# State-space layer and quantized FFN on eight cores: first loads ahead of the role's reading, w1 in quarter tiles, blocks 7 and 8 in a new order

### What does this kernel compute?

```python
# x: (4, 8192, 1024); layer norm over the last axis, without weights
def attn(x, W_in, W_out, ...):            # N = 64 states
    u = einsum('bld,nd->bln', x, W_in)
    h = h * Abar + u_t * Bbar             # a scan over the 8192 tokens
    return einsum('bln,dn->bld', h * C, W_out)

def quant_weight(w):                      # ternary weights
    s = clip(mean(abs(w)), 1e-5)
    return clip(round(w / s), -1, 1) * s
def quant_act(x):                         # per token, 8 bits
    scale = 127 / clip(max(abs(x), -1), 1e-5)
    return clip(round(x * scale), -128, 127) / scale
def ffn(x, w1, w2):                       # w1: (4096, 1024), w2: (1024, 4096)
    h = gelu(quant_act(x) @ quant_weight(w1).T, approximate=False)
    return quant_act(h) @ quant_weight(w2).T

x = x + attn(layernorm(x), ...)
x = x + ffn(layernorm(x), w1, w2)
```

### What was edited?

Loads. `pcol`, the first two blocks, `winT`, `woutT` and the first w1 tile are issued before SyncE reads its role, by both kinds of core, and GpSimd's constants are made before it reads its own. w1 and w2 lie in DRAM as four contiguous quarters per tile; w1 is loaded by quarters on SyncE's queue. On the odd core every second chunk from 17 on is followed by a quarter tile; the remaining quarters follow the last chunk. w2 too is issued by SyncE, no longer by GpSimd, one DMA per tile of rows of 4 KB. The odd core takes the sums of absolutes of w1's tiles 0 and 1 inside its prefix (after chunks 10 and 26).

Order of the work. `mm1` of block 8 follows that of block 7 directly; then comes `mm2(6)`, where `mm2(6)`, most of `mm1(8)` and `mm2(7)` stood. The first pair is no longer a special case: like the others it ends with two second products (of blocks 7 and 8) and prepares blocks 11 and 12. The two passes of `k2round(7)` are split around Gelus of block 8. `fin`, `stats`, `scan` and the stores follow suit.

```diff
-                   ("w1t", (NWT, 128, 4096)), ("w2t", (NWT, 128, 4096)),
+                   ("w1t", (NWT, 4, 128, 1024)), ("w2t", (NWT, 4, 128, 1024)),
...
+        def load_w1(sp, i, p):
+            sp.dma_start(out=wtile[i][:, p * 1024:(p + 1) * 1024],
+                         in_=dr["w1t"][i, p]).then_inc(S[f"w{i}"], 16)
...
             if later:
                 sp.dma_start(out=prow, in_=dr["prow"][:, :]).then_inc(S["par"], 16)
-                for c in range(FIRST):
+                part = 4
+                for c in range(2, FIRST):
                     if c >= RING:
                         sp.wait_ge(S["pG"], c - RING + 1)
                     sp.dma_start(out=xr[c % RING], in_=dr["xh"][c]).then_inc(S[f"xr{c % RING}"], 16)
...
+                    if c >= RING and c % 2:
+                        load_w1(sp, part // 4, part % 4)
+                        part += 1
+                for i in range(2):
+                    sp.dma_start(out=xbe[i], in_=dr["xo"][i]).then_inc(S[f"xe{i}"], 16)
+                for p in range(part, 4 * NWT):
+                    if p == 24:
+                        sp.wait_ge(S["pG"], RING + 4)
+                    elif p == 28:
+                        sp.wait_ge(S["pG"], RING + 8)
+                    load_w1(sp, p // 4, p % 4)
             else:
...
+                for p in range(4, 4 * NWT):
+                    load_w1(sp, p // 4, p % 4)
+            for i in range(NWT):
+                sp.wait_ge(S["q1"], i + 1)
+                sp.dma_start(out=wtile[i].rearrange("p (q c) -> p q c", q=4),
+                             in_=dr["w2t"][i].rearrange("q p c -> p q c")).then_inc(S[f"w{i}"], 16)
...
         @block.sync
         def _(sp):
+            sp.dma_start(out=pcol, in_=dr["pcol"][:, :]).then_inc(S["par"], 16)
+            for c in range(2):
+                sp.dma_start(out=xpl[c], in_=dr["xh"][c]).then_inc(S[f"xe{c}"], 16)
+            sp.dma_start(out=winT_f, in_=dr["winT"][:, :]).then_inc(S["wtl"], 16)
+            sp.dma_start(out=wout_f, in_=dr["woutT"][:, :]).then_inc(S["wol"], 16)
+            for p in range(4):
+                load_w1(sp, 0, p)
             role = sp.value_load(role_d[0:1, 0:1])
...
@@ ScalarE, prefix
+                    if c == 10:
+                        absum(0, 4096, wab, "abs1", 1)
+                    elif c == 26:
+                        absum(1, 4096, wab, "abs1", 1)
@@ ScalarE, blocks 7 and 8
+            for gi in range(4):
+                gelu(7, gi)
+            xnorm(10)
+            for gi in range(4, 8):
+                gelu(7, gi)
             gelu(8, 0)
             gelu(8, 1)
+            hbf(10)
             gelu(8, 2)
-            hbf(11)
             gelu(8, 3)
-            xnorm(12)
+            k2scaled(7)
             for gi in range(4, 8):
                 gelu(8, gi)
+            xnorm(11)
+            k2int(7)
             k2round(8)
@@ VectorE, blocks 7 and 8
             mix(9)
+            scan(10)
             hmax(7, 2)
             hmax(7, 3)
             hscale(7)
-            scan(10)
+            stats(11)
+            hmax(8, 0)
+            hmax(8, 1)
             mix(10)
-            fin(6)
-            scan(11)
-            stats(12)
-            hmax(8, 0)
-            wdiff3(0)
-            hmax(8, 1)
-            wdiff3(1)
-            mix(11)
             hmax(8, 2)
             hmax(8, 3)
             hscale(8)
             xsums(0)
+            wdiff3(0)
+            wdiff3(1)
@@ TensorE, blocks 7 and 8
             mm1(7, 4, 8)
             mmu(10)
-            mm2(6, 0, 16)
+            mm1(8, 0, 4)
             mmy(10)
-            mm2(6, 16, 32)
-            mm1(8, 0, 2)
-            mmu(11)
-            mm1(8, 2, 6)
-            mmy(11)
-            mm1(8, 6, 8)
-            mm2(7)
+            mm1(8, 4, 8)
+            mm2(6)
@@ TensorE, the pairs
-                late = PAIR0 - 1 if q == 0 else c0 - 2
-                nxt = (c0 + 2, c1 + 2) if q > 0 else (c1 + 2, own)
+                late = c0 - 2
+                nxt = (c0 + 2, c1 + 2)
...
                 mm2(late, 16, 32)
-                if q > 0:
-                    mm2(c1 - 2)
+                mm2(c1 - 2)
```

More of the change, by code:

```diff
@@ L64, in build_nc @@
     xr = [at(96 + 4 * j, D) for j in range(8)] + [at(160 + 4 * j, D) for j in range(9)]
+    xpl = [at(150 + 4 * j, D) for j in range(2)]
     win_f = at(128, D, F32, 64)
@@ L191, in wait_kT, with wait_xb, first_half, wait_xh @@
                 eng.wait_ge(S[f"kT{c % 2}"], 16 * (c // 2))
-        def wait_xb(eng, c):
+        def wait_xb(eng, c, later):
+            if c < 2:
+                eng.wait_ge(S[f"xe{c}"], 32 if later else 16)
+            else:
+                eng.wait_ge(S[f"xl{c}" if c < NX else f"xm{c % NX}"], 16 * max(1, c // NX))
+        def first_half(c):
+            return xpl[c] if c < 2 else xr[c % RING]
+        def wait_xh(eng, c):
             if c < 2:
@@ L255, in sync_program @@
             tk2(1)
+            txn(3)
             tk1(2)
-            txn(3)
+            txn(4)
             tk1(3)
-            txn(4)
             txn(5)
@@ L275, in sync_program @@
             tk1(9)
+            tk2(7)
             txn(11)
-            tk2(7)
-            txn(12)
-            load(13)
             tk1(10)
@@ L283, in sync_program @@
                 c0, c1 = PAIR0 + 2 * q, PAIR0 + 2 * q + 1
-                if q > 0:
[L285 to L289, removed]
+                load(c0 + 4)
+                if c1 + 2 < own:
+                    txn(c1 + 2)
                 if c0 + 4 < own:
@@ L315, in gpsimd_program @@
             if later:
[L316 to L332, removed]
                 for c in range(FIRST):
@@ L337, in gpsimd_program @@
                     g.tensor_tensor(inv[c % 4], ve[c % 4], nhalf, ALU.pow).then_inc(S["pinv"], 1)
[L338 to L343, removed]
             def inv1(c):
@@ L373, in gpsimd_program @@
             inv2_(1)
-            for i in range(NWT):
-                g.wait_ge(S["q1"], i + 1)
-                g.dma_start(out=wtile[i], in_=dr["w2t"][i]).then_inc(S[f"w{i}"], 16)
             load(2)
@@ L384, in gpsimd_program @@
             inv1(3)
+            inv2_(2)
             inv1(4)
@@ L392, in gpsimd_program @@
             inv2_(5)
-            for b in range(4, 8):
+            for b in range(4, 7):
                 store(b - 2)
                 inv1(b + 3)
-                if b == 7:
-                    inv1(11)
                 inv2_(b + 2)
+            store(5)
+            inv1(10)
+            inv2_(9)
+            inv1(11)
             inv2_(10)
-            store(6)
-            inv1(12)
-            inv2_(11)
             for q in range(pairs(own)):
                 c0, c1 = PAIR0 + 2 * q, PAIR0 + 2 * q + 1
-                store(PAIR0 - 2 if q == 0 else c1 - 4)
-                if q > 0 and c1 + 2 < own:
+                store(c1 - 4)
+                if c1 + 2 < own:
                     inv1(c1 + 2)
@@ L409, in gpsimd_program @@
                     inv1(c0 + 4)
-                if q > 0 and c0 + 2 < own:
+                if c0 + 2 < own:
                     inv2_(c0 + 2)
@@ L413, in gpsimd_program @@
                     inv2_(c1 + 2)
-                if q > 0:
-                    store(c0 - 2)
+                store(c0 - 2)
             for c in range(own - 3, own):
@@ L422, in _ @@
         def _(g):
+            g.iota(pos, pattern=[[-128, FIRST]], base=FIRST * 128 - 1, channel_multiplier=-1,
+                   allow_small_or_imprecise_dtypes=True)
+            g.memset(ones, 1.0)
+            g.memset(nhalf, -0.5)
+            g.memset(tu, TU)
+            g.memset(magic, MAGIC)
+            g.memset(nmagic, -MAGIC)
+            g.iota(ident_f, pattern=[[-1, 128]], base=0, channel_multiplier=1,
+                   allow_small_or_imprecise_dtypes=True)
+            g.drain().then_inc(S["gp"], 1)
             role = g.value_load(role_d[0:1, 0:1])
@@ L441, in scalar_program, with absum @@
             s.drain().then_inc(S["abar"], 1)
+            def absum(w, part, acc, sem, lap):
+                s.wait_ge(S[f"w{w}"], 64 if lap == 1 else 80)
+                s.activation(junk[:, 0:part], wtile[w][:, 0:part], AF.Abs, bias=0.0, scale=1.0,
+                             accum_out=acc[:, w:w + 1], saturate=False)
+                s.drain().then_inc(S[sem], 1)
             if later:
@@ L477, in xnorm @@
                 s.wait_ge(S["inv1"], c + 1)
-                wait_xb(s, c)
+                wait_xb(s, c, later)
                 if c < 2:
@@ L499, in scalar_program @@
             s.activation(s1(97), nhalf, AF.Gelu, bias=0.0, scale=1.0)
-            absum(0, 4096, wab, "abs1", 1)
+            if not later:
+                absum(0, 4096, wab, "abs1", 1)
             xnorm(0)
             xnorm(1)
-            absum(1, 4096, wab, "abs1", 1)
+            if not later:
+                absum(1, 4096, wab, "abs1", 1)
             hbf(0)
@@ L507, in scalar_program @@
             absum(3, 4096, wab, "abs1", 1)
```

(86 more changed lines are left out.)

28 lines of the change are left out of this document (3 added, 25 removed).

### Where does the old version spend its time?

How to read it: one execution, slowest core, us unless ns; L and a number is a source line. 1 busy time by engine, 2 the same in 40 slices (tenths; PEclk the granted TensorE clock), 3 DMA queues, 4 the chain that set the end, 5 groups by cost and what they waited for, 6 DMA issues and landing times.

```text
span 1098.5 us, 14675 instructions; the slowest of 8 cores (1090.2 to 1098.5 us)
## 1 busy us (share of the span) xinstructions
PE 955.4 (87%) x4336; PEld 416.9 (38%) x4336; DVE 740.7 (67%) x1210; ACT 607.6 (55%) x613; POOL 115.9 (11%) x189
## 2 busy tenths in 40 slices
PE   5964157088799999995999999999999999999995
PEld 1322023033344444441444444444444444444442
DVE  6835578876877777683767676767676868676500
ACT  2314799813255445456666666666666666656630
POOL 2320030221000010000010101010101010101000
PEclk9986578598899999997999999999999999999998
DMA  8999059263364433315152626262626271606051
GB/s 286 340 367 320 0 228 383 58 113 80 88 123 97 96 85 88 91 38 112 30 123 71 125 70 128 69 131 65 135 60 137 55 144 49 151 14 135 1 117 41
DMA packets 205879, 132.95 MB, mean 121 GB/s; under 512 B 191328, under 2 KB 191328, under 8 KB 203744
## 3 DMA queue, kind: packets, MB, share of 16 engines
q1 hardware_dynamic: 198304, 79.48, 33.1%
q0 software_dynamic: 7488, 52.43, 12.9%
HBM read 67.93 MB, written 16.25 MB: 77 GB/s over the span
## 4 chain that ended last, share of the span: by engine, by line
PE 74%; DMA 6%; DVE 6%; ACT 5%; DVEq 3%; issue 3%; ACTq 2%; POOL 1%; SPq 0%; POOLq 0%
PE pw L1169 36%; PE pw L1241 21%; PE pw L1126 5%; DMA BIG<-xh 4%; PE pr L1241 3%; PE pr L1126 3%; PE pu L1138 2%; ACT BIG L454 2%; PE py L1107 1%; PE py L1108 1%; ACT BIG L459 1%; DMA BIG<-BIG 1%; ACTq L456 1%; PE py L1148 1%; ACTq L460 1%
## 5 line engine op out<-in xcount | busy, mean ns | idle before, releaser
L1169 PE MATMUL pw<-BIG 128*128 128x512 fp8e4 x1984 | 436.7, 380 | 21.0 <-DMA BIG<-BIG 19.7
L1169 PEld LDWEIGHTS pw<-BIG 128*128 128x128 bf16 x1984 | 191.9, 98 | 256.9 <-issue 29.2
L1241 PE MATMUL pw<-BIG 128*128 128x512 fp8e4 x1056 | 243.8, 383 | 14.2 <-ACT BIG L601 8.3
L801 DVE TENSOR_REDUCE sm<-BIG 128x1 f32<-128x1024 f32 x124 | 147.0, 1212 | 17.0 <-ACT BIG L473 13.1
L1241 PEld LDWEIGHTS pw<-BIG 128*128 128x128 f16 x1056 | 103.1, 99 | 144.1 <-issue 24.7
L601 ACT COPY BIG<-pw 128x512 f32<-128x512 f32 x132 | 77.0, 583 | 108.0 <-PE pw L1241 108.0
L554 ACT ACTIVATE BIG<-BIG,sm 128x4096 f16<-128x4096 f32 x28 | 106.2, 3794 | 51.7 <-DVE sm L822 51.7
L605 ACT ACTIVATE BIG<-BIG,sm 128x512 f32<-128x512 f32 x132 | 93.7, 719 | 48.3 <-DVE BIG L967 48.3
L967 DVE TENSOR_TENSOR BIG<-pw,BIG 128x512 f32<-128x512 f32 x88 | 60.6, 689 | 81.5 <-ACT BIG L601 51.7
L1126 PE MATMUL pw<-BIG 128*128 128x512 fp8e4 x384 | 96.8, 406 | 19.4 <-DVE BIG L859 9.4
L557 ACT ACTIVATE BIG<-BIG,sm 128x4096 bf16<-128x4096 f16 x28 | 103.8, 3709 | 2.6
(11 more groups left out here) (130 smaller groups left out, 887.0 us busy)
## 6 DMA issues: line engine op xcount, KB each, us to landing
BIG<-xh SPq DMA_DIRECT2D x33, 512.0 KB, 18.6
BIG<-w1t POOLq DMA_DIRECT2D x8, 2048.0 KB, 29.7
BIG<-w2t POOLq DMA_DIRECT2D x8, 2048.0 KB, 17.1
out<-BIG POOLq DMA_DIRECT2D x31, 512.0 KB, 3.6
BIG<-xo SPq DMA_DIRECT2D x26, 512.0 KB, 4.4
BIG<-xo POOLq DMA_DIRECT2D x5, 512.0 KB, 6.0
BIG<-BIG SPq DMA_TRANSPOSE x89, 3.2
BIG<-win SPq DMA_DIRECT2D x1, 256.0 KB, 11.6
```

The lines of the kernel that those rows point to most:

```text
L801: v.tensor_reduce(am4[:, 4 * ((c + 1) % 2) + j:4 * ((c + 1) % 2) + j + 1], h_of(c)[:, j * 1024:(j + 1) * 1024], AX.X, ALU.max, apply_absol ...
L1169: i = t.matmul(po[:, d * 512:(d + 1) * 512], k2T[c % 2][:, m, :], t2T[m // 4][:, m % 4, d * 512:(d + 1) * 512], start=(m == 0), stop=(m == ...
L1241: m = t.matmul(bank, a[:, k, :], w[:, k, :], start=start and k == 0, stop=k == 3, skip_group_check=not start)
```

### How fast was the old version?

| | |
|---|---|
| time, median of three | 1101.8 us |
| profiled execution | 1100.06 us, its span 1098.5 us (core 7) |
| even cores (first 33 blocks) 0, 2, 4, 6 | 1093.6, 1091.8, 1090.2, 1091.3 us |
| odd cores (prefix, last 31 blocks) 1, 3, 5, 7 | 1094.3, 1096.2, 1097.6, 1098.5 us |
| busy on core 7 | PE 955.4, DVE 740.7, ACT 607.6 us |
| core 7, 60 to 100 us | PE busy 21.1, DMA share 1.00, 374 GB/s |
| core 7, 100 to 130 us | PE busy 8.1, DMA share 0.23, 75 GB/s |
| core 4, 0 to 60 us | DMA share 0.77, 255 GB/s |
| core 4, 100 to 130 us | DMA share 0.99, 394 GB/s |
| core 4, 440 to 480 us | PE busy 27.8, granted clock 0.83 |
| core 4, 520 to 1098 us | PE busy 560.3, granted clock 0.99 |

### What was predicted before the run?

Both kinds of core were taken as bound first by loads, later by a TensorE hole. Even: 1093.6 - 7 - 11 = 1075.6; odd: 1098.5 - 25 - 11 = 1062.5; plus 2 to 3 us above the span: 1077 us, range 1066 to 1088.

### What happened to the run time?

The kernel now needs 1.5% less time.

Four runs of each: before 1101.4 us (1098.0 to 1102.9), with the change 1082.7 us (1082.6 to 1087.7); ratio 0.9845, interval 0.9815 to 0.9876. The forecast time was 1077 us, with a range of 1066 to 1088. The fall is 18.7 us by the medians; 24.8 had been forecast.

The account below looks back on a forecast made before the run.

Parts of the forecast that it names:

- the even cores' w1 arrives sooner: Even cores' start: the w1 wait, 21.9 to 71.8 us, should end 8 to 12 us sooner; 7 us kept.
- w2 would give some back: Even cores: the 24.1 us w2 wait gives part back, overlapping the odd core's loads and moving in 4 KB rows.
- the odd cores' threshold of w1 would come 25 us sooner: Odd cores: chunks get priority over weight tiles, w1 still lands near 105 us, its threshold (140.5) comes some 25 us sooner.
- two sums inside the prefix save their time behind it: Odd cores: two sums of absolutes taken inside the prefix, the others following each landing; part of the 25 us, not sized separately.
- the second product moved into the first pair fills the old hole: TensorE, 440 to 480 us: a moved 13.8 us second product covers 12.2 us of missing work, about 14 with the clock.
- the join before the first pair would cost about 3 us: Before the first pair, VectorE's work while one second product runs opens a new hole of perhaps 3 us; net 11.
- The last step of the sum: Even cores set the end at 1075.6 us; the time stands 2 to 3 us above the span, giving 1077.

Follow-up runs that it names:

- the orders alone: The kernel before with both new orders of work (blocks 2 and 3; blocks 7 and 8 with the first pair) and the old loads: 1087.1 us, ratio 0.9902.
- the early order undone: The change with the order of work for blocks 1 to 3 put back to that of before: 1088.7 us, ratio 0.9894.
- prow second: The change with the small load of prow issued as the second DMA of all, by both kinds of core: 1076.6 us, ratio 0.9813.
- the sums after the prefix: The change with the odd core's sums of absolutes of w1's tiles 0 and 1 taken after the prefix, as before: 1079.1 us, ratio 0.9818.

### Why the direction was right and the size too large

**The main cause.** The kernel went from 1101.4 to 1082.7 us because three separate stretches were shortened, none of them by much over 8 us: the loads (5.5 us when run alone: 1093.2 us, where the kernel before took 1098.7 on that chip), a new order of work for blocks 1 to 3 (5 to 6 us: without it the change takes 1088.7 us, 0.9894 of the kernel before instead of 0.9845) and a new order around blocks 7 and 8 (4 us on the odd core 7, 7 us on the even core 4). Both orders together, with the old loads, took 1087.1 us. Behind the first pair of blocks the two kernels run step for step: the addition that ends a block comes, for every later block, 17.9 us earlier on core 4 and 17.1 on core 7.

**That the even cores' w1 arrives sooner** was right, but its size was too large. The wait for it ended 5.1 us earlier (66.7 instead of 71.8 us), where 8 to 12 had been forecast, and 7 net of w2. The loads issued first ran out: SyncE's reading of its role took 6.8 us on core 4, its queue stood for another 5.0, and from 15 to 21 us the DMA engines were little over half busy. The part of the forecast in which w2 would give some back did not come: that wait lasted 24.8 us against 24.1, on w2 in 4 KB rows.

**That the odd cores' threshold of w1 would come 25 us sooner** is the step that failed; it came 4.9 us sooner. The forecast took the 45.8 us wait for chunks as the thing that ended last, and took every sum to follow its tile's landing. Two things stood behind it:
- What the prefix (the odd cores' pass over the 33 blocks before their own) won by the chunks' priority, it lost at its start. It is a chain of 33 steps of 1.83 us, 60 us in all beside its stops. It took 70.4 us instead of 85.0, but started at 24.3 us instead of 11.9, because ScalarE waited for a small load that had been put behind nine others and behind the reading of the role. So it ended at 94.6 us instead of 96.8. With that load second in the queue it started at 11.1 us and ended at 87.5, and the odd cores ended 7.4 us earlier (kernel 1076.6 us, on another chip). The Trainium skill, in "DMA: Bandwidth & Descriptors", section "Queues, rings and completion order", says that each DMA engine consumes a queue's descriptors in ring order; the trace agrees: this small load took 2.4 us to land behind one other small one and 7.2 behind nine.
- After the prefix the chain isn't made of transfers. From its end to the rounding of w1 it is 40.9 us of waiting for block 0's statistics and scan and of sums on ScalarE, the same 40.9 in three kernels in which the prefix ended at 94.6, 90.2 and 87.5 us. Before the change it was 43.7; the 2.8 us less come most likely from two copies on ScalarE that the change puts behind the sum of tile 5 (it waits 1.3 us for them instead of 4.4; not tested alone). With the 2.2 us by which the prefix ends earlier they make up the 4.9 us that were won. The sums of tiles 2 to 7 followed each other with 0.16 us between them, but for two copies, and never waited for a landing.

**That two sums inside the prefix save their time behind it** was wrong in sign. With both moved back behind the prefix the rounding of w1 started 4.4 us earlier and the odd cores ended 4.8 us earlier (1075.1 instead of 1079.9; kernel 1079.1 us, measured on another chip). Each 3.6 us sum stands in ScalarE's stream ahead of the next chunk's weights and stops TensorE (1.6 us of idle time, and the slack used up), while behind the prefix ScalarE has 7.5 and 3.7 us of idle time where they cost nothing. The Trainium skill, in "TensorE: Matmul & The Clock Gate", section "Architectural detail: the array is 16× 32×32, not 1× 128×128", calls ScalarE's queue strictly first in, first out; the trace agrees: the weights of the chunk behind the sum came 4.6 us after those before it (51.8 and 47.3 us), where the step is 1.83 otherwise.

**That the second product moved into the first pair fills the old hole** was right. Of the 12.2 us that TensorE lacked between 440 and 480 us on core 4, nothing is left (40.0 us busy of 40 in that window, clock 1.00 instead of 0.83, and no idle time from 420 to 560 us either). **That the join before the first pair would cost about 3 us** was the mis-sized term. TensorE idles there 9.4 us on core 4 and 11.3 on core 7, where it idled 1.5 before, and behind the hole it runs its first matmuls at the lower of its clocks, 1.2 GHz (eight of them in 3.57 us instead of 1.89). That is 9.6 and 12.3 us in all (measured to the end of the first twelve matmuls). The forecast looked at how much work VectorE had there. What held it was SyncE's order: the transpose of block 10's activations was issued behind the transpose of block 7's rounded ones, which waited for ScalarE and took 4.8 to 4.9 us of the queue, and behind one more. With this one line moved up the hole fell back to 1.5 us on both cores and the kernel took 1071.1 us; the gain around the first pair was then 16.8 and 16.1 us on the two cores, instead of 7.2 and 3.9. So of the 16 us that the reordering could win there, 10 to 12 were lost again in the order of a queue that does no arithmetic.

**What the forecast left out:** the order of blocks 1 to 3, 5 to 6 us on nearly every core (3.6 on one). It stands in the full diff as a few moved lines, and no term of the sum stood for them. It made up for a part of the odd cores' shortfall: 25 + 11 = 36 us were forecast for them, and 7.8 + 5.4 + 3.9 = 17.1 came on core 7. On the even cores it hid the other two errors: 7 + 11 = 18 us were forecast, and 5.2 + 5.5 + 7.2 = 17.9 came on core 4, which is luck. So is a part of how near the time came. Since the even cores had been forecast to end last by 13 us, a 17 us error on the odd ones moved the forecast time by 6 us only. (The last step of the sum doesn't add up either: 1075.6 and 2 to 3 us are about 1078, not 1077.)

**Left open:** which of the moved lines of blocks 1 to 3 carries their 5.4 us; which of the many edits of the loads carries their 4 to 6 us; and why the gain around the first pair on core 7 is 3.9 us in the change and 4.8 to 6.6 in four experiments with the same order there (the orders alone, the early order undone, prow second, the sums after the prefix). Core 4 has 6.4 to 7.2 in the same five. The hole before the first pair is part of it: 11.3 us on core 7 in the change and 9.4 to 10.2 in the four, where the transpose ahead of the urgent one held the queue 2.5 us and 1.2 to 1.6.

### What carries over to other kernels?

When a long wait for transfers is taken away, follow the chain that comes next from its first link: here a load of 32 KB, issued tenth and behind a slow reading, started a chain of 60 us and more 12 us late. Work that is moved into a pipeline "where there is room" costs what it delays in the in-order stream of its engine; look first for idle time behind the pipeline. When a piece of work is moved to fill a hole, read the queues of the place it left too, those of the DMA issuer among them: one transpose behind another, which waits for a third engine, cost 10 to 12 us here, of the 16 that filling the hole could win.

### What did the runs show of the hardware?

The reading of the role, a load of one word from DRAM into a register of SyncE, got dearer by being put behind the loads. Chain of core 7 before, and then with the change (SPq is SyncE's queue; L306 and L326 are the reading):

```profile
1.05 0.86 SPq L306
1.94 0.46 SPq L306
```

```profile
6.12 2.85 SPq L326
8.99 1.50 SPq L326
```

1.3 us before, 4.4 with the change on core 7, 6.8 on core 3 and on core 4. Over all eight cores it is 1.3 to 1.6 us before and 3.6 to 7.1 with the change, where nine loads are issued ahead of it; with ten ahead of it, the small load of `prow` being the second, it took 7.9 us on core 7 (7.0 to 15.0 us). So issuing loads ahead of the reading hides it only for those loads; everything issued behind it comes later.
